# Gated recurrence on eight cores: warm-up matmuls in three portions, seventh pair finished on VectorE, last decay scan moved

### What does this kernel compute?

```python
forget_gate = sigmoid(einsum('bsd,hd->bsh', x, W_f) + b_f)
input_gate = sigmoid(einsum('bsd,hd->bsh', x, W_i) + b_i)
gate_sum = forget_gate + input_gate + EPS
forget_norm = forget_gate / gate_sum
input_norm = input_gate / gate_sum
new_info = input_norm * (einsum('bsd,hd->bsh', x, W_h) + b_h)
log_cumprod = cumsum(log(forget_norm + EPS), axis=1)
padded = concatenate([zeros, log_cumprod], axis=1)
scaling = exp(log_cumprod[:, -1:, :] - padded[:, :-1, :])
hidden = cumsum(scaling * new_info, axis=1) + exp(log_cumprod) * cond[:, None, :]
out = x + hidden        # x is 128 x 128 x 512 (batch, time, dim), f32; W are 512 x 512
```

### Which lines change?

It makes three edits. TensorE issues 14 warm-ups, waits for the first x chunk, issues 3, waits for the first W chunk, and issues 3 more, where it had issued 12 without a wait. `WHOLE` falls from 7 to 6: the seventh pair (units 12 and 13) no longer has its base stored and its sum added by a DMA; VectorE adds the base, and SyncE's queue stores the result. The decay scan of the last pair goes ahead of the gating of pair 0 on VectorE.

```diff
@@ -35,13 +35,15 @@
 LATE_W = 2
 
 RAW_SLOT = 2
-WARM_UPS = 12
+WARM_UPS = 14
+
+CAST_WARM_UPS = 3
 
 MOVED = 4
 
 BY_UNIT = 5
 
-WHOLE = PAIRS - 1
+WHOLE = PAIRS - 2
 EPS = 1e-8
 FORGET, INPUT, CAND = range(3)
 GATES = (FORGET, INPUT)
@@ -608,8 +610,8 @@
                 weigh(k)
             norm_forget(last)
             norm_input(last)
+            decay_base(last)
             gate(0)
-            decay_base(last)
             sum_info(0)
             decay_left(last, 0)
             decay_left(last, 1)
@@ -651,9 +653,9 @@
                 cols = slice((2 * j + kind) * P, (2 * j + kind + 1) * P)
                 return wg_high[:, q, c, cols], wg_low[:, q, c, cols]
 
-            def warm_up():
+            def warm_up(count):
                 ones = nc.const_aps.tensor(1.0, [P, TOK], BF16)
-                for _ in range(WARM_UPS):
+                for _ in range(count):
                     nc.tensor.matmul(logit_bank[BANKS - 1][:, :], ones[:, 0:P], ones, start=True, stop=True)
 
             def first_part(tiles, c, low_w, low_x):
@@ -693,7 +695,12 @@
                     done = nc.tensor.matmul(bank[:, :], low, xh, start=False, stop=c == KC - 1)
                 done.then_inc(logits_ready, 1)
 
-            warm_up()
+
+            warm_up(WARM_UPS)
+            pe.wait_ge(first_x_loaded[0], 16)
+            warm_up(CAST_WARM_UPS)
+            pe.wait_ge(w_loaded[0], 16)
+            warm_up(CAST_WARM_UPS)
             first_gates()
             for n in range(4, len(order)):
                 u, kind = order[n]
```

### What did one profiled run look like?

The page is one execution under the profiler, slowest core; times in us unless marked ns, Lnnn a source line. Parts: engine busy times, 40 slices in busy tenths (PEclk is TensorE's granted clock), DMA queues, the critical chain, the costliest instruction groups (busy, mean ns, idle before and its releaser), DMA issues.

```text
span 163.0 us, 1903 instructions; the slowest of 8 cores (144.5 to 163.0 us)
## 1 busy us (share of the span) xinstructions
PE 156.1 (96%) x588; PEld 126.6 (78%) x588; DVE 117.0 (72%) x99; ACT 86.3 (53%) x96; POOL 24.4 (15%) x42
## 2 busy tenths in 40 slices
PE   7899999999999999999999999999999999999970
PEld 2388888888888888888888888888888888888850
DVE  0429616997885875878758849838699968886483
ACT  3438469999599599689379469555611310000000
POOL 7000220042202112020200200100022221042310
PEclk9998888888888888888888888888888888888886
DMA  4999389828994984985283073074009969879853
GB/s 82 256 235 350 125 269 225 273 33 145 231 213 83 233 176 94 225 178 124 87 134 130 0 128 132 0 113 148 6 4 154 120 114 127 106 69 170 114 78 117
DMA packets 6922, 22.82 MB, mean 140 GB/s; under 512 B 1024, under 2 KB 1024, under 8 KB 6144
## 3 DMA queue, kind: packets, MB, share of 16 engines
q0 software_dynamic: 3312, 14.22, 50.0%
q1 hardware_dynamic: 3600, 8.48, 15.8%
HBM read 14.77 MB, written 7.93 MB: 139 GB/s over the span
## 4 chain that ended last, share of the span: by engine, by line
PE 93%; DMA 3%; DVE 1%; issue 1%; DVEq 1%; ACT 0%; SPq 0%; ACTq 0%
PE logits L691 28%; PE logits L693 28%; PE logits L692 28%; PE logits L662 9%; DMA weight<-w_gates_dram 3%; DVE retain L528 0%; DVEq L54 0%; ACT wg_high L344 0%; DVE retain L571 0%; SPq L220 0%; DVEq L568 0%; DVEq L569 0%; DVEq L505 0%; DVEq L526 0%; ACTq L343 0%
## 5 line engine op out<-in xcount | busy, mean ns | idle before, releaser
L691 PE MATMUL logits<-x_high,wg_high 128*128 128x512 f32 x108 | 46.8, 433 | 0.0
L692 PE MATMUL logits<-x_low,wg_high 128*128 128x512 f32 x108 | 46.8, 433 | 0.0
L693 PE MATMUL logits<-x_high,wg_low 128*128 128x512 f32 x108 | 46.8, 433 | 0.0
L693 PE MATMUL logits<-x_high,wc_low 128*128 128x512 f32 x64 | 27.7, 433 | 0.0
L691 PE MATMUL logits<-x_high,wc_high 128*128 128x512 f32 x64 | 27.7, 433 | 0.0
L692 PE MATMUL logits<-x_low,wc_high 128*128 128x512 f32 x64 | 27.7, 433 | 0.0
L693 PEld LDWEIGHTS logits<-x_high,wg_low 128*128 128x128 f32 x108 | 23.6, 218 | 4.8
L692 PEld LDWEIGHTS logits<-x_low,wg_high 128*128 128x128 f32 x108 | 23.6, 218 | 4.8
L691 PEld LDWEIGHTS logits<-x_high,wg_high 128*128 128x128 f32 x108 | 23.6, 218 | 4.8
L482 DVE TENSOR_TENSOR_SCAN state<-retain,start_at 128x1032 f32<-128x1032 f32 x8 | 18.5, 2308 | 2.9 <-ACT retain L369 2.9
L459 DVE TENSOR_TENSOR total<-forget,weight 128x1024 f32<-128x1024 f32 x8 | 9.8, 1223 | 14.3 <-ACT weight L352 14.3
(11 more groups left out here) (53 smaller groups left out, 161.8 us busy)
## 6 DMA issues: line engine op xcount, KB each, us to landing
state<-x_rows_dram POOLq DMA_DIRECT2D x8, 516.0 KB, 6.1
out_dram<-state SPq DMA_DIRECT2D x7, 516.0 KB, 2.8
weight<-w_gates_dram SPq DMA_DIRECT2D x8, 256.0 KB, 7.9
x_high<-x_dram POOLq DMA_DIRECT2D x2, 1024.0 KB, 8.4
x_low<-x_dram POOLq DMA_DIRECT2D x2, 1024.0 KB, 10.1
out_dram<-state POOLq DMA_DIRECT2D x3, 516.0 KB, 6.3
x_tile<-x_rows_dram SPq DMA_DIRECT2D x4, 258.0 KB, 8.1
state<-x_rows_dram SPq DMA_DIRECT2D x2, 516.0 KB, 7.5
```

What stands on the lines that cost most here:

```text
L691: nc.tensor.matmul(bank[:, :], high, xh, start=c == 0, stop=False)
L692: nc.tensor.matmul(bank[:, :], high, xl, start=False, stop=False)
L693: done = nc.tensor.matmul(bank[:, :], low, xh, start=False, stop=c == KC - 1)
```

### What were the times without the change?

| | before |
|---|---|
| device time, median of 3 (lowest, highest) | 164.54 us (164.53, 164.66) |
| the profiled execution: device time, span of its slowest core | 164.54 us, 163.0 us |
| TensorE busy | 156.1 us, 96% of the span |
| VectorE, ScalarE, GpSimd busy | 117.0, 86.3, 24.4 us |
| share of TensorE in the chain that ended last | 93% |
| spans of cores 0 to 7 | 161.9, 162.9, 163.0, 161.9, 144.5, 144.5, 162.3, 161.8 us |
| mean granted clock of cores 0 to 7 | 0.825, 0.821, 0.821, 0.824, 0.992, 0.983, 0.825, 0.823 |

### What did the forecast say?

TensorE was taken to bound the kernel: 164.54 us plus 1.1 us for the later first real matmul, less a little for other cores, and nothing from the tail, gave 165.5 us, range 164.6 to 166.3 us.

### Did it help?

The kernel now needs 11.1% less time.

| | before | after |
|---|---|---|
| device time, median (lowest, highest), 4 executions each | 164.53 us (163.50, 164.66) | 146.41 us (146.38, 165.47) |
| ratio, 95% interval | | 0.8895 [0.8869, 0.8921] |
| the profiled execution: device time, span of its slowest core | 164.54 us, 163.0 us | 146.41 us, 144.8 us |
| mean granted clock, lowest and highest core | 0.821, 0.992 | 0.990, 0.995 |

In all four executions the kernel before took 163.5 us or more. The changed kernel took 146.4 us in three and 165.47 us in one. A ratio leaves out the executions in which one die fell behind the other, here the one at 165.47 us, while a median counts them all, so that the two can differ a little. The ratio of 0.8895 therefore sets a kernel before that ran at the limited clock beside a changed kernel that ran at the full one.

A forecast was written before the change was run, and what follows sets the result against it.

The forecast's parts named there:

- The step that failed: From 12.79 us on, TensorE was taken as busy throughout at 0.26 us a matmul, granted clock 0.81.
- late start: Ahead of real work on the slowest core, eight more warm-ups delay the first real matmul by 1.0 to 1.4 us.
- The rival named in the prediction: Slow cores keep the higher clock longer, or lighter DMA traffic shortens the last store: 164.0 us; chance of faster 0.12.
- The end of the kernel: Last units: gating unit 15 at 158.07 us stays released by TensorE, so the tail's changes do not shift the end.
- finishing adds: Units 12 and 13 on DVE: adds of 0.70 us each fit into 1.06 us idle before a unit's candidate gating.
- plain stores: At the end of the kernel, they and the moved scan take nothing off the path.

The follow-up runs named there:

- tail edits: Kernel before with the seventh pair finished on VectorE and the last decay scan moved, twelve warm-ups kept: 155.17 us against 155.35 us, ratio 0.9976.

### Why was the prediction wrong?

**The main cause of the measured outcome is the clock granted to TensorE: about 0.82 on six cores of the kernel before, 0.99 on all cores of the changed one. No run shows that the change set it.** The forecast was 165.5 us against 164.54 us, and the changed kernel measured 146.41 us, a ratio of 0.8895 [0.8869, 0.8921]. On a chip that granted both kernels the full clock, the same two kernels took 146.86 and 146.82 us, ratio 1.0005 [0.9982, 1.0028]. There, the kernel before had every core at 0.98 or more in 17 of 19 executions and took 165 us in two, and the changed kernel had 10 of 11 and took 165.91 us in one. In the first comparison the kernel before had been at the limited clock in 4 executions of 4, going by its times, and the changed one in 1 of 4.

**The step that failed** took the 0.81 of the profile as a property of the kernel: after 12.79 us, "at 0.26 us a matmul and a granted clock of 0.81". The sum added a late start of 1.1 us to a base that itself moves by 18 us, and put a change of the base at nothing. At 1.00 a matmul takes 0.226 us and not 0.260 us, and over the 552 that follow the first 24 this makes 19 us. The profile before held the sign of it: cores 4 and 5 did the same work in 144.5 us at 0.992 and 0.983, while cores 6 and 7 on the same die stood at 0.825 and 0.823. A range that went down to 164.6 us had no room for an execution in which all eight cores do as those two did.

**That 0.81 is a limit which answers to data was shown.** With zeros as the moving operand, the same number of instructions and the same waits, the kernel before fell from 155.73 to 146.49 us on one chip, with TensorE at 1.00 in 20 to 90 us. The engines behind TensorE then had constant values too, so that this is shown of the data of the kernel and not of TensorE's alone. The Trainium skill, page "TensorE: Matmul & The Clock Gate", section "Seeing it yourself", describes a peak-current limiter that takes the clock to 13/16 under dense matmuls, and says that all-zero operands don't trip it. By that page, 13/16 is 0.8125, and the trace's 0.81 agrees. The page also says that the limiter takes the whole die and holds while the load lasts; there the runs differ, as two cores of a die stood at 0.992 and 0.983 beside two at 0.825 and 0.823, and as a core of another chip went from 0.81 in one stretch to 0.93 and 0.95 in later ones under unbroken matmuls.

**That the change keeps the clock up was not borne out.** Twenty warm-ups in one run, without the waits, left the clocks near 0.91 on one chip and were slower, 1.0064 [1.0034, 1.0095]. The changed kernel whole took 156.66 against 155.73 us on another, with core means of 0.88 to 0.95 in both. The rival named in the prediction, that unbroken activity keeps the higher clock longer, was put at 164.0 us; it missed the size by far, and the runs give no support to it as the source of the 18 us. Whether the change shifts the odds of the limited clock where the first comparison ran stays open. If five limited executions fell on eight by chance, all four of one kernel and one of the other would come up in 4 of 56 ways, one in fourteen. At the odds of the chip that gave the full clock in 17 executions of 19, four limited ones out of four would come up once in some 8000 draws. So the odds of the first comparison were very likely other ones, for a reason that is not on record, and no later run is known to have fallen on its chip.

**The late start came out right in the mean of the cores.** It was forecast at 1.0 to 1.4 us, and the mean first real matmul of a core moved from 6.2 to 7.3 us. The forecast had worked it out on core 2, with the twenty warm-ups ending at 8.1 to 8.5 us; there they ended at 7.1 us and real work began at 6.77 us where it had begun at 7.10 us. Their length differs from core to core and from run to run, and the close size is in part luck. Where both kernels drew the limited clock, the changed one took 165.47 against 164.53 us, 0.9 us more and close to the forecast of 165.5; on another chip 165.91 against 164.76 and 165.03. These are single executions. At the full clock the warm-ups' share was about 0.9 us. They also did something that the forecast left out. With twelve warm-ups, zeros and the tail edits, one core waited 1.89 us ahead of its first real matmul, its clock was then at 0.50 in 8 to 10 us, and it took 145.5 us where the others took 143.2 to 143.9 us; with twenty no traced core waited there.

**The end of the kernel was misjudged for the full clock.** The forecast had the finishing adds fit into 1.06 us of VectorE's idle time and the plain stores give nothing. At 0.81 the figures allow this, as a unit takes TensorE 12 x 0.26 = 3.1 us, though the tail edits were traced at no such clock throughout; alone they were 0.9976 [0.9946, 1.0006] where the core means were about 0.91. At 1.00 a unit is ready every 2.71 us, VectorE needs 2.87 us for one with its add, and it bounds the last units. The accumulating DMAs are then also closer to the end: the last was issued 2.7 us ahead of the first plain store on core 4 of the kernel before, at 0.99, and 3.5 us ahead on core 2, at 0.82. SyncE's two last stores took long to land on core 4 and not on core 2, and in the changed kernel, at 0.99, the median is again short:

```profile
core 4 of [0, 1, 2, 3, 4, 5, 6, 7], span 144.5 us
...
DMA to landing us min/median/max: 3.9/5.0/6.1
```

```profile
core 2 of [0, 1, 2, 3, 4, 5, 6, 7], span 163.0 us
...
DMA to landing us min/median/max: 2.0/2.0/2.0
```

```profile
core 3 of [0, 1, 2, 3, 4, 5, 6, 7], span 144.8 us
...
DMA to landing us min/median/max: 2.1/2.1/4.4
```

What this gives and takes can be read on two cores at 0.99. Core 4 of the kernel before started real work at 6.46 us, and this is its last candidate gating:

```profile
137.63 0.75 DVE L528 SCALAR_TENSOR_TENSOR retain<-logits,bias,weight 128x512 f32<-128x512 f32 x1
```

On core 3 of the changed kernel the first real matmul starts at 7.99 us, 1.5 us later, and the last candidate gating at 139.84 us, 2.2 us later, so that VectorE's adds cost about 0.7 us. From that gating to the end of the span it is 5.0 us and not 6.9 us, 1.9 us less. The sum is the 0.3 us by which the two spans differ, 144.5 and 144.8 us.

With zeros, the tail edits alone took 145.77 us on the chip where the kernel before took 146.82 us at nearly the same clock, 0.9944 [0.9911, 0.9977]. So at the full clock the tail edits give about 0.8 us (0.3 us of it may be the zeros, as the kernel before took 146.49 us with them on another chip), the warm-ups take about 0.9 us, and the sum is no change.

### What carries over to other kernels?

Read the granted clock of every core before the sum: where it differs between cores that do the same work, the base of the sum is a draw, and a comparison is only worth what its executions at like clocks say. Work out the forecast once for each level, since what fits into idle time at 0.81 may bound the end at 1.00. A gain of this size from an edit of this size should be repeated on another chip, and run once with zeroed operands to take the limit out, before it is credited to the edit.

### What did the runs show of the hardware that was not expected?

- The course of the limit differed between chips with the same kernel: every core at 0.98 or more in 17 executions of 19 on one, core means of 0.88 to 0.93 in all 25 on another, where a traced core of a like kernel went between 0.81 and 0.95 in stretches of 10 to 50 us.
- It need not take a whole die: in one execution, cores 4 and 5 stood at 0.992 and 0.983, cores 6 and 7 at 0.825 and 0.823; in the 165.47 us execution of the changed kernel only cores 6 and 7 fell, to 0.823 and 0.828, and the other six kept 0.989 to 0.995.
- Zeros as the moving operand were worth 9.2 us of 155.73 us on a chip where the core means of this kernel were 0.88 to 0.95.
- TensorE's clock was at 0.50 after 3.22 us without a matmul, and stayed there for about 5 us of real matmuls; all eight cores of that run, idle for 1.9 to 3.5 us, show 0.50 to 0.62 in 10 to 12 us. The idle stretch of 0.72 us in the kernel before had no such effect, as the granted clock was still 1.00.
- A 258 KB store took 3.9 to 6.1 us to land where the last accumulating DMA had been issued 2.7 us ahead of the first of them and the DMA share was 1.15 in 138 to 140 us, and 2.0 us where it was 3.5 us ahead and the share 0.34 in 158 to 160 us.
